# A gated cross-attention and block-quantized feed-forward layer: new step orders on all engines, and bias additions that wait for the last transposing DMA

## The chip, the cores and the metric

The kernel runs on the eight cores of one Trainium2 chip, with the same program on each and no traffic between them. A core has five engines that run their own instruction streams and meet only at semaphores: TensorE (matmuls and transposes into PSUM), VectorE, ScalarE (activations and their table loads), GpSimd (POOL in the profile) and SyncE (SP, which here only issues DMAs). All DMAs of a core share its 16 DMA engines. Those that SP issues go into one hardware queue (q1), those that GpSimd issues, all of them accumulating, into a software queue (q0). The metric is the device time in microseconds of the slowest core, and lower is better.

## What is computed

The input has 32 batches of 256 tokens of width 512; a core takes four batches, 1,024 tokens. `ctx` is a second input of the same shape, and both gates are one number each.

```
x = x + tanh(g_xattn) * (gelu_tanh(layernorm(x) @ ctx.T) @ ctx)      # per batch
h = gelu(bq(layernorm(x)) @ bq(w_fc).T + b_fc)                        # 512 -> 2048
x = x + tanh(g_ffn) * (bq(h) @ bq(w_proj).T + b_proj)                 # 2048 -> 512

bq(v):  for each block of 32 along the last axis
        e = floor(log2(max(abs(block)))); scale = 2 ** (e - 3)
        q = round(block / scale) * scale
```

## The kernel before, in words

A token tile is 128 tokens: eight tiles m = 0 to 7, two for each batch b = 0 to 3. The feed-forward part works on two halves g of four tiles (512 tokens), and on 16 hidden tiles t of 128.

Loads, all issued by SP in one written order: `x` of each batch (512 KB), `ctx` as `cols` and as `rows` (512 KB each a batch), `w_fc` in five pieces `fc_raw` (two of 512 KB, three of 1 MB), `w_proj` in four pieces of 1 MB (`proj_front`, `proj_tail`) and the two biases.

Attention: VectorE makes the statistics (stats1), GpSimd the reciprocal deviation (rstd_1), VectorE (tiles 0 to 3) or ScalarE (4 to 7) the normalised `xn` (norm1). TensorE transposes it (`turn("xn", m)`) into a ring of two PSUM banks, ScalarE copies it out (`copy`). `scores(b, half)` multiplies with `cols`, `gelu1(b)` makes `act1`, `mix(m)` multiplies with `rows`, and VectorE adds the result (residual1). Then the second layernorm: stats2, moments2, rstd_2 on GpSimd, norm2 on ScalarE.

Quantization of tokens: VectorE takes the block maxima of batch b (x_max), the steps (x_steps), and rounds (x_int, x_rounded) into `xq`. SP's `turn_x(b)` waits for that and transposes `xq` into `xqT` by a DMA.

Quantization of `w_fc`: ScalarE takes magnitudes of a loaded piece (magnitudes_fc), VectorE the maxima (fc_max) and a rounding constant (fc_magics), and `turn("fc", t)` on TensorE transposes a tile, adds the constant and takes it off again. `TURNS` lists the order of all turns, since they share the ring and the count of `copied`. For `w_proj`, ScalarE takes magnitudes, VectorE reduces them and fills `projT` with the rounding constant (proj_max, proj_other, proj_fill, one for each half of the columns), GpSimd's `add_proj(c)` issues an accumulating DMA that adds the raw piece, and VectorE takes the constant off again (proj_rounded).

Feed-forward: `fc(g, t)` is four matmuls of 128x512; `fc(g, 0)` waits for `xqT_in` of both batches of its half (`pe.wait_ge(xqT_in[2 * g + 1], 16)`). ScalarE makes `hid` (gelu) and its magnitudes, VectorE reduces these over all 16 tiles (hidden_max) to a rounding constant for each token (hidden_shift). The hidden values of half 0 are rounded by VectorE for the first four tiles (round_hidden) and by three accumulating DMAs for the rest: VectorE fills `hq` with the constant (fill_with_shift), GpSimd's `add_hidden(n)` adds `hid`. Half 1 is rounded by VectorE. TensorE sums the projection weights (block_sums, sixteen matmuls), which VectorE copies out (weight_sums). `project(g, n, m)` multiplies piece n of the hidden tiles for token tile m, `take_off_shift(g, m)` removes the constant.

Result: `gate_bias()` on GpSimd scales `proj_bias` with the gate, `add_bias(g)` issues an accumulating DMA of 1 MB that adds it to the four token tiles of half g of `x`. For half 0 ScalarE scales the product (result) and GpSimd's `add_result(m)` adds it to `x`; for half 1 VectorE adds it (residual2). SP stores each tile.

Nothing is scheduled by a planner here: the order on each engine is the written list of calls. GpSimd's DMAs are issued in the order of its list, and a call that waits holds all behind it.

## Time and profile before

| | us |
|---|---|
| time, median of 3 runs (lowest to highest) | 137.46 (137.04 to 138.02) |
| time of the profiled execution | 137.23 |
| span of its slowest core, core 3 | 135.4 |
| spans of the other cores | 132.6 to 135.0 |
| span of core 6 | 134.7 |
| TensorE busy, core 3 | 113.2 (84%) |
| VectorE busy | 91.0 (67%) |
| ScalarE busy | 80.3 (59%) |
| GpSimd busy | 26.2 (19%) |

The span runs from the first to the last instruction of a core; what lies between it and the time is before and behind the program. Matmuls overlap in the pipeline, so a busy TensorE is one that has work, not one at its peak. In the rows further on, L447 is the line of the fc matmuls, L430 of mix, L456 of block_sums, L235 of the transposing DMA, L315 of add_proj, L332 of add_bias, L321 of add_hidden, L930 of proj_fill, L869 of x_int and L673 of magnitudes_fc.

### The profile page before, as it was taken

Reading aid. Unit: us, or ns where it says so; the run is one execution under the profiler, and the core shown is the slowest. Engines: PE = TensorE matmul, PEld = TensorE weight load, DVE = VectorE, ACT = ScalarE, POOL = GpSimd, SP = SyncE. Lnnn points to the kernel's source line nnn. Section 1 sums busy time; section 2 is a strip of 40 time slices with the busy share of each in tenths; the row PEclk is TensorE's granted clock in tenths of the full one; section 3 lists DMA queues with packets and bytes.
Section 4 is the critical chain, followed back from the end, with each engine's and each line's share of the span. In section 5 each row is a group of like instructions: output and inputs, shape, how many; then the busy total and the mean of one; then the engine's idle time right before and its main releaser. Section 6 shows DMA issues by size and latency. Waiting matters only on the chain.

```text
span 135.4 us, 1743 instructions; the slowest of 8 cores (132.6 to 135.4 us)
## 1 busy us (share of the span) xinstructions
PE 113.2 (84%) x618; PEld 66.1 (49%) x618; DVE 91.0 (67%) x170; ACT 80.3 (59%) x108; POOL 26.2 (19%) x51
## 2 busy tenths in 40 slices
PE   0157769999999999999997602999999999999990
PEld 0147654785798776595432200344444444444430
DVE  1376282889889999889999990029940689990242
ACT  4025564677788698989899960628899911420000
POOL 2043300142050500360750000000370000360000
PEclk9999977999999999999999975799999999999998
DMA  3999999999999999299999996000099999299434
GB/s 108 225 309 212 380 305 371 307 369 306 356 308 148 302 332 206 43 120 136 129 127 126 184 164 103 0 0 5 0 129 134 139 158 193 38 175 253 191 119 184
DMA packets 11341, 25.03 MB, mean 185 GB/s; under 512 B 5060, under 2 KB 5060, under 8 KB 10436
## 3 DMA queue, kind: packets, MB, share of 16 engines
q1 hardware_dynamic: 8688, 18.10, 45.8%
q0 software_dynamic: 2640, 6.82, 34.6%
q8 instruction: 5, 0.08, 0.2%
q14 instruction: 4, 0.03, 0.1%
q10 hardware_dynamic: 4, 0.00, 0.0%
HBM read 14.95 MB, written 2.10 MB: 126 GB/s over the span
## 4 chain that ended last, share of the span: by engine, by line
PE 65%; DMA 17%; DVE 10%; issue 2%; SPq 1%; ACT 1%; DVEq 0%
PE ps_o L430 11%; PE ps_o L481 10%; DMA fc_raw<-w_fc_dram 9%; DMA xqT<-xq 8%; PE ps_h L414 8%; PE ps_h L447 6%; PE ps_t L481 5%; PE ps_t L447 5%; PE ps_h L481 5%; PE ps_t L394 4%; DVE xmax L851 3%; PE ps_o L456 3%; PE ps_t L396 2%; PE ps_t L395 2%; DVE pabs L909 2%
## 5 line engine op out<-in xcount | busy, mean ns | idle before, releaser
L447 PE MATMUL ps_h<-xqT,fcT 128*128 128x512 bf16 x64 | 16.6, 403 | 8.4 <-issue 7.2
L394 PE MATMUL ps_t<-eye,fc_raw 128*128 128x128 f32 x64 | 15.6, 284 | 1.9 <-issue 1.9
L430 PE MATMUL ps_o<-ctx,act 128*128 128x512 f32 x32 | 16.5, 642 | 0.0
L666 ACT ACTIVATE habs<-hid 128x1024 bf16<-128x1024 bf16 x16 | 16.3, 1066 | 0.0
L414 PE MATMUL ps_h<-norm,ctx 128*128 128x256 f32 (+1 forms) x80 | 16.2, 352 | 0.0
L447 PE MATMUL ps_t<-xqT,fcT 128*128 128x512 bf16 x64 | 15.3, 379 | 0.0
L481 PE MATMUL ps_o<-projT,hq 128*128 128x512 bf16 x64 | 14.8, 379 | 0.0
L447 PEld LDWEIGHTS ps_h<-xqT,fcT 128*128 128x128 bf16 x64 | 6.3, 103 | 17.3 <-issue 11.4
L656 ACT ACTIVATE hid<-ps_h,fc_bias 128x512 f32<-128x512 f32 x16 | 10.7, 692 | 6.4 <-PE ps_h L447 6.4
L396 PE MATMUL ps_t<-minus,fcmagic 128*128 128x128 bf16 x64 | 14.3, 224 | 0.0
L395 PE MATMUL ps_t<-eye,fcmagic 128*128 128x128 bf16 x64 | 14.3, 223 | 0.0
L414 PEld LDWEIGHTS ps_h<-norm,ctx 128*128 128x128 f32 x80 | 13.0, 202 | 1.1 <-ACT norm L630 0.2
L656 ACT ACTIVATE hid<-ps_t,fc_bias 128x512 f32<-128x512 f32 x16 | 10.8, 691 | 3.2 <-PE ps_t L447 3.2
L988 DVE TENSOR_TENSOR hq<-hid,hshift 128x1024 bf16<-128x1024 f32 (+2 forms) x9 | 11.5, 1340 | 0.0
L630 ACT CAST fcT<-ps_t 128x512 bf16<-128x512 f32 x16 | 9.1, 581 | 3.5 <-PE ps_t L396 3.5
L394 PEld LDWEIGHTS ps_t<-eye,fc_raw 128*128 128x128 f32 x64 | 9.2, 144 | 3.6 <-issue 3.3
L885 DVE TENSOR_TENSOR fcabs<-fcabs 128x512 bf16<-128x512 bf16 (+5 forms) x25 | 8.0, 321 | 3.7 <-ACT fcabs L673 3.0
L447 PEld LDWEIGHTS ps_t<-xqT,fcT 128*128 128x128 bf16 x64 | 6.3, 98 | 7.5
L481 PEld LDWEIGHTS ps_o<-projT,hq 128*128 128x128 bf16 x64 | 6.3, 98 | 7.5
L673 ACT ACTIVATE fcabs<-fc_raw 128x2048 bf16<-128x2048 bf16 (+1 forms) x5 | 7.8, 1570 | 3.1 <-DMA fc_raw<-w_fc_dram 3.1
L630 ACT COPY norm<-ps_t 128x512 f32<-128x512 f32 x8 | 4.5, 580 | 8.5 <-PE ps_t L385 8.5
L827 DVE SCALAR_TENSOR_TENSOR x<-ps_o,gate,x 128x512 f32<-128x512 f32 x8 | 6.0, 749 | 4.7 <-PE ps_o L430 4.6
(87 smaller groups left out, 185.2 us busy)
## 6 DMA issues: line engine op xcount, KB each, us to landing
fc_raw<-w_fc_dram SPq DMA_DIRECT2D x3, 1024.0 KB, 21.0
x<-x_dram SPq DMA_DIRECT2D x4, 512.0 KB, 7.9
ctx<-cols_dram SPq DMA_DIRECT2D x4, 512.0 KB, 19.1
ctx<-rows_dram SPq DMA_DIRECT2D x4, 512.0 KB, 19.8
proj_front<-w_proj_dram SPq DMA_DIRECT2D x2, 1024.0 KB, 26.5
proj_tail<-w_proj_dram SPq DMA_DIRECT2D x2, 1024.0 KB, 28.0
x<-proj_bias POOLq DMA_DIRECT2D x2, 1024.0 KB, 15.2
out_dram<-x SPq DMA_DIRECT2D x8, 256.0 KB, 2.1
```

The lines of the kernel that those rows point to most:

```text
L394: pe.matmul(out, fc_raw[:, n, k * P:(k + 1) * P], eye[:], is_transpose=True, start=True, stop=False)
L395: pe.matmul(out, magic, eye16[:], start=False, stop=False)
L396: mm = pe.matmul(out, magic, minus16[:], start=False, stop=True)
L414: mm = pe.matmul(ps_h[:, b % RING, c * S + tokens.start:c * S + tokens.stop], cols[:, b, k, c * P:(c + 1) * P], xnT[:, b % RING, k, tokens ...
L430: mm = pe.matmul(ps_o[:, m % (RING * MB), :], act1[:, b, c, (m % MB) * P:(m % MB + 1) * P], rows[:, b, c, :], start=(c == 0), stop=(c == F ...
L447: mm = pe.matmul(hidden_bank(t), fcT[:, t, k, :], xqT[:, GT * g:GT * (g + 1), k, :], start=(k == 0), stop=(k == KT - 1))
L481: mm = pe.matmul(result_bank(GT * g + m), hq[g][:, t, m * P:(m + 1) * P], projT[:, :, t, :], start=(g == 0 and t == 0), stop=(last and t = ...
L630: nc.scalar.copy(dst, src).then_inc(copied, 1)
L656: nc.scalar.activation(hid[g][:, t, :], hidden_bank(t), ACT.Gelu, bias=fc_bias[:, t:t + 1]).then_inc(gelu_done, 1)
L666: nc.scalar.activation(habs[:, c % RING, 2 * k:2 * k + 2, :], upper(hid[g][:, t:t + 2, :]), ACT.Abs).then_inc(habs_ready, 1)
L885: nc.vector.tensor_tensor(fcabs[:, t:end, :half], fcabs[:, t:end, :half], fcabs[:, t:end, half:2 * half], ALU.max).then_inc(fcmax_done, 1)
L988: nc.vector.tensor_tensor(hq[g][:, at, :], hid[g][:, at, :], hshift[g][:].unsqueeze(1).broadcast_to([P, at.stop - at.start, TOK]), ALU.add ...
```

## The change

No computation is added or removed. One wait is added: `add_bias(g)` on GpSimd now waits for the semaphore of the last transposing DMA, `turn_x(3)`, so that neither bias addition is issued ahead of its landing. Everything else is a new order of the same calls, on SP, GpSimd, TensorE, ScalarE and VectorE.

```diff
-TURNS = [("xn", 0), ("xn", 1), ("xn", 2), ("fc", 0), ("xn", 3), ("xn", 4), ("xn", 5), ("fc", 1), ("fc", 2),
-         ("fc", 3), ("xn", 6), ("xn", 7), ("fc", 4), ("fc", 5), ("fc", 6), ("fc", 7), ("fc", 8), ("fc", 9),
+TURNS = [("xn", 0), ("xn", 1), ("xn", 2), ("fc", 0), ("xn", 3), ("fc", 1), ("fc", 2), ("xn", 4), ("fc", 3),
+         ("xn", 5), ("xn", 6), ("xn", 7), ("fc", 4), ("fc", 5), ("fc", 6), ("fc", 7), ("fc", 8), ("fc", 9),
...
@@ SP @@
             load_cols(0)
-            load_x(2)
             load_fc(0)
             load_fc(1)
             load_rows(0)
+            load_x(2)
             load_fc(2)
             load_cols(1)
+            load_x(3)
             load_rows(1)
-            load_x(3)
...
+            load_cols(3)
             load_fc(4)
-            load_cols(3)
             load_proj(0)
             load_proj(1)
-            load_proj_bias()
+            load_proj(2)
             load_rows(3)
-            load_proj(2)
             load_proj(3)
             turn_x(1)
+            turn_x(0)
+            load_proj_bias()
             load_fc_bias()
-            turn_x(0)
             turn_x(2)
             turn_x(3)
...
@@ GpSimd, add_bias @@
                 pool.wait_ge(x2n_ready, MT)
+                pool.wait_ge(xqT_in[B - 1], 16)
                 pool.dma_start(x[:, GT * g:GT * (g + 1), :], proj_bias[:].unsqueeze(1).broadcast_to([P, GT, D]),
@@ GpSimd @@
             rstd_2(1)
-            gate_bias()
-            add_proj(0)
             rstd_2(2)
             add_proj(1)
+            rstd_2(3)
+            add_proj(0)
+            add_proj(3)
             add_proj(2)
-            rstd_2(3)
-            add_proj(3)
+            gate_bias()
             add_bias(0)
+            add_bias(1)
             add_hidden(1)
             add_hidden(2)
             add_hidden(3)
-            add_bias(1)
             add_result(0)
+            add_result(1)
             add_result(2)
-            add_result(1)
             add_result(3)
@@ TensorE @@
             fc(1, 1)
-            block_sums()
             fc(1, 2)
...
             fc(1, 7)
+            block_sums()
...
@@ ScalarE @@
-            magnitudes(0, 5)
             gelu(1, 0)
...
             gelu(1, 2)
+            magnitudes(0, 5)
             gelu(1, 3)
+            magnitudes(0, 6)
+            magnitudes(0, 7)
...
@@ VectorE @@
             norm1(1)
             stats1(2)
-            stats1(3)
+            copy_gates()
             norm1(2)
...
             moments2(3)
             x_max(2)
             x_steps(2)
+            proj_max(1)
+            proj_other(1)
+            proj_fill(1)
             x_int(2)
...
             round_hidden(0, 0)
+            weight_sums()
```

Three places of it as the engines have them. First the head of SP's queue. Before, behind the first two loads of x and that of cols 0 (the row with ctx<-cols_dram), x 2 comes ahead of the first two pieces of w_fc:

```order
L212 DMA x<-x_dram 128x1024 x2
L215 DMA ctx<-cols_dram 128x1024
L212 DMA x<-x_dram 128x1024
L222 DMA fc_raw<-w_fc_dram 128x1024 x2
L218 DMA ctx<-rows_dram 128x1024
L222 DMA fc_raw<-w_fc_dram 128x2048
L215 DMA ctx<-cols_dram 128x1024
```

And now:

```order
L212 DMA x<-x_dram 128x1024 x2
L215 DMA ctx<-cols_dram 128x1024
L222 DMA fc_raw<-w_fc_dram 128x1024 x2
L218 DMA ctx<-rows_dram 128x1024
L212 DMA x<-x_dram 128x1024
L222 DMA fc_raw<-w_fc_dram 128x2048
L215 DMA ctx<-cols_dram 128x1024
```

The two small pieces of w_fc and rows 0 have moved ahead by one load of x, which now stands behind rows 0.

Second, GpSimd from an add_proj of the first half on to the hidden additions (the rows with rstd and shift are rstd_2(3)). Before (projT<-proj_front and proj_tail are add_proj, x<-proj_bias is add_bias):

```order
L315 DMA projT<-proj_front 128x2048 [waits pfill_done]
L315 DMA projT<-proj_tail 128x2048 [waits pfill_done]
L304 TENSOR_SCALAR rstd<-mv 128x2 [waits mv2_done]
L306 TENSOR_TENSOR rstd<-rstd,power 128x2 [waits eps2_done]
L307 TENSOR_SCALAR shift<-mv 128x2
L310 TENSOR_TENSOR shift<-shift,rstd 128x2 [waits negated2,rstd2_done]
L315 DMA projT<-proj_tail 128x2048 [waits pfill_done]
L332 DMA x<-proj_bias 128x4x512 [waits x2n_ready,bias_ready]
L321 DMA hq_53<-hid_50 128x2048 [waits hq_filled] x3
L332 DMA x<-proj_bias 128x4x512 [waits x2n_ready,bias_ready]
```

And now:

```order
L315 DMA projT<-proj_front 128x2048 [waits pfill_done]
L304 TENSOR_SCALAR rstd<-mv 128x2 [waits mv2_done]
L306 TENSOR_TENSOR rstd<-rstd,power 128x2 [waits eps2_done]
L307 TENSOR_SCALAR shift<-mv 128x2
L310 TENSOR_TENSOR shift<-shift,rstd 128x2 [waits negated2,rstd2_done]
L315 DMA projT<-proj_front 128x2048 [waits pfill_done]
L315 DMA projT<-proj_tail 128x2048 [waits pfill_done] x2
L326 TENSOR_SCALAR proj_bias<-proj_bias,gate 128x512 [waits gate_ready,proj_bias_in]
L333 DMA x<-proj_bias 128x4x512 [waits xqT_in3,x2n_ready,bias_ready] x2
L321 DMA hq_53<-hid_50 128x2048 [waits hq_filled] x3
```

The last rstd_2 stands between the two additions of the first half, the two of the tail stand together, the scaling of the bias stands behind them, and both bias additions, each with the new wait for xqT_in3, stand ahead of the three hidden additions.

Third, VectorE around the filling of the second half of projT (the row with projT<-pshift is proj_fill(1), the row with xq<-x2n is x_int(2)). Before:

```order
L846 TENSOR_SCALAR pshift<-pexp 128x256 [waits pboth_done]
L930 COPY projT<-pshift 128x4096 [waits fcexp_done,pshift_done]
L832 BN_STATS bn<-x 128x6 [waits x2_ready]
L837 BN_AGGR mv<-bn 128x2 [waits bn2_done] x2
L851 TENSOR_REDUCE xmax<-x2n 128x32 [waits x2n_ready]
L842 TENSOR_SCALAR xexp<-xmax 128x32 [waits xmax_done]
L859 TENSOR_SCALAR xstep<-xexp 128x32 [waits xexp_done]
L861 TENSOR_SCALAR xinv<-xstep 128x32 [waits xstep_done]
L869 TENSOR_TENSOR xq<-x2n,xinv 128x1024 [waits xqT_in0,xinv_done]
```

And now:

```order
L862 TENSOR_SCALAR xinv<-xstep 128x32 [waits xstep_done]
L910 TENSOR_TENSOR pabs<-pabs 128x8x256 [waits pabs_ready]
L910 TENSOR_TENSOR pabs<-pabs 128x4x256 [waits pmax_done]
L910 TENSOR_TENSOR pabs<-pabs 128x2x256 [waits pmax_done]
L910 TENSOR_TENSOR pabs<-pabs 128x256 [waits pmax_done]
L913 TENSOR_SCALAR pexp<-pabs 128x256 [waits pmax_done]
L919 COPY pother<-pexp 64x256 [waits pmask_done]
L920 COPY pother<-pexp 64x256
L923 TENSOR_TENSOR pexp<-pexp,pother 128x256 [waits pother_done]
L847 TENSOR_SCALAR pshift<-pexp 128x256 [waits pboth_done]
L931 COPY projT<-pshift 128x4096 [waits fcexp_done,pshift_done]
L870 TENSOR_TENSOR xq<-x2n,xinv 128x1024 [waits xqT_in0,xinv_done]
```

The statistics of the last tile, the moments and the maxima and steps of batch 2 have moved ahead of the reduction and the filling, which stand directly in front of x_int(2).

## Rows read from the trace of the kernel before

**Rows 1.** Timeline of TensorE, core 3: start us, us, line, operation, tiles, count, [idle before].
```profile
19.63 3.00 PE L430 MATMUL ps_o<-ctx,act 128*128 128x512 f32 x4
...
83.97 3.18 PE L447 MATMUL ps_h<-xqT,fcT 128*128 128x512 bf16 x8 [7.24 <-issue]
```

**Rows 2.** Chain that ended last, core 3: start us, us, what.
```profile
2.84 12.14 DMA fc_raw<-w_fc_dram
15.00 1.06 ACT fcabs L673
...
63.27 1.23 DVE projT L930
...
67.76 1.23 DVE xq L869
...
71.42 11.50 DMA xqT<-xq
...
87.15 3.45 PE ps_o L456 x16
...
132.15 0.75 DVE x L995
```

**Rows 3.** Timeline of SyncE, core 3 (the same columns).
```profile
2.11 0.69 SPq L212 DMA_DIRECT2D x<-x_dram  x1
...
71.42 2.41 SPq L235 DMA_TRANSPOSE xqT<-xq  x1
```

**Rows 4.** Chain that ended last, core 6.
```profile
core 6 of [0, 1, 2, 3, 4, 5, 6, 7], span 134.7 us
...
81.14 3.57 PE ps_h L447 x8
84.71 4.72 PE ps_o L456 x16
```

**Rows 5.** The page, the span in 40 slices: granted TensorE clock.
```profile
PEclk9999977999999999999999975799999999999998
```

**Rows 6.** Timeline of GpSimd, core 3.
```profile
64.80 0.86 POOL L315 DMA_DIRECT2D projT<-proj_tail  x1 [4.56 <-DVE projT L930]
...
67.46 0.91 POOL L315 DMA_DIRECT2D projT<-proj_tail  x1 [0.24 <-issue]
69.36 1.30 POOL L332 DMA_DIRECT2D x<-proj_bias  x1 [0.98 <-ACT x2n L644]
96.97 2.62 POOL L321 DMA_DIRECT2D hq<-hid  x3 [26.30 <-DVE hq L977]
```

**Rows 7.** DMA issues, core 3: count, KB each, us to landing.
```profile
x<-x_dram SPq DMA_DIRECT2D x1, 512.0 KB, 9.6
...
projT<-proj_tail POOLq DMA_DIRECT2D x1, 512.0 KB, 6.2
...
projT<-proj_tail POOLq DMA_DIRECT2D x1, 512.0 KB, 7.7
...
x<-proj_bias POOLq DMA_DIRECT2D x1, 1024.0 KB, 12.7
...
xqT<-xq SPq DMA_TRANSPOSE x1, 5.0
```

**Rows 8.** DMA queues in 74:76, 76:78 (two) and 82:83: packets, MB, share.
```profile
q1 hardware_dynamic: 2, 0.00, 0.2%
...
q0 software_dynamic: 161, 0.33, 96.3%
q1 hardware_dynamic: 151, 0.04, 15.1%
...
q1 hardware_dynamic: 946, 0.23, 131.4%
```

**Rows 9.** Timeline of TensorE, core 6.
```profile
17.73 1.94 PE L430 MATMUL ps_o<-ctx,act 128*128 128x512 f32 x4
```

**Rows 10.** Timeline of GpSimd, core 6.
```profile
61.83 0.86 POOL L315 DMA_DIRECT2D projT<-proj_tail  x1 [4.56 <-DVE projT L930]
```

More of the change, by code:

```diff
@@ L496, in _ @@
             mix(1)
+            turn("fc", 1)
+            turn("fc", 2)
+            scores(1, 0)
             turn("xn", 4)
-            scores(1, 0)
+            scores(1, 1)
+            turn("fc", 3)
+            mix(2)
             turn("xn", 5)
-            scores(1, 1)
-            turn("fc", 1)
-            mix(2)
-            turn("fc", 2)
             mix(3)
-            turn("fc", 3)
+            turn("xn", 6)
             scores(2, 0)
-            turn("xn", 6)
             turn("xn", 7)
@@ L516, in _ @@
             turn("fc", 7)
+            mix(5)
             turn("fc", 8)
-            mix(5)
             turn("fc", 9)
@@ L559, in _ @@
             fc(1, 14)
-            project(0, 0, 3)
             project(0, 0, 0)
@@ L563, in _ @@
             project(0, 0, 1)
+            project(0, 0, 2)
+            project(0, 0, 3)
+            project(0, 1, 1)
             project(0, 1, 3)
-            project(0, 0, 2)
+            project(0, 1, 2)
             project(0, 1, 0)
-            project(0, 1, 2)
-            project(0, 1, 1)
+            project(0, 2, 0)
             project(0, 2, 3)
-            take_off_shift(0, 3)
-            project(0, 2, 2)
-            project(0, 2, 0)
+            take_off_shift(0, 0)
             project(0, 2, 1)
@@ L588, in _ @@
+            take_off_shift(0, 3)
+            take_off_shift(1, 3)
+            project(0, 3, 3)
+            project(1, 0, 3)
+            take_off_shift(1, 1)
+            project(1, 1, 3)
+            project(0, 3, 2)
+            project(1, 0, 1)
+            project(1, 1, 2)
+            project(1, 0, 0)
+            project(1, 2, 3)
+            project(1, 1, 1)
+            project(1, 2, 2)
+            project(1, 3, 2)
+            project(1, 2, 1)
             project(1, 1, 0)
+            project(1, 3, 3)
@@ L744, in _ @@
             copy("fc", 13)
-            norm2(4)
-            norm2(5)
+            gelu(0, 0)
             copy("fc", 14)
+            norm2(6)
             copy("fc", 15)
-            gelu(0, 0)
             gelu(0, 1)
+            norm2(7)
             gelu(0, 2)
+            gelu(0, 3)
             magnitudes(0, 0)
-            gelu(0, 3)
             gelu(0, 4)
-            norm2(6)
-            norm2(7)
+            magnitudes(0, 1)
             gelu(0, 5)
@@ L759, in _ @@
             gelu(0, 7)
-            magnitudes(0, 1)
             magnitudes(0, 2)
@@ L764, in _ @@
             gelu(0, 10)
+            magnitudes(0, 3)
             gelu(0, 11)
+            magnitudes(0, 4)
             gelu(0, 12)
@@ L794, in _ @@
             magnitudes(1, 4)
+            magnitudes(1, 5)
             gelu(1, 15)
-            magnitudes(1, 5)
             magnitudes(1, 6)
@@ L1021, in _ @@
             stats1(4)
+            x_max(0)
             fc_magics(2)
-            x_max(0)
+            x_steps(0)
             residual1(2)
-            x_steps(0)
             stats2(2)
@@ L1028, in _ @@
             stats2(3)
+            moments2(1)
             x_int(0)
-            moments2(1)
             fc_max(3)
+            fc_magics(3)
+            x_max(1)
+            x_steps(1)
+            x_int(1)
             x_rounded(0)
             fc_max(4)
-            x_max(1)
-            fc_magics(3)
-            x_steps(1)
-            x_int(1)
-            fc_magics(4)
             x_rounded(1)
@@ L1041, in _ @@
             stats2(4)
+            fc_magics(4)
+            residual1(5)
+            stats2(5)
+            moments2(2)
             proj_max(0)
-            residual1(5)
             proj_other(0)
-            stats2(5)
+            residual1(6)
             proj_fill(0)
-            residual1(6)
-            moments2(2)
+            stats2(6)
             residual1(7)
-            stats2(6)
-            proj_max(1)
-            proj_other(1)
-            proj_fill(1)
             stats2(7)
@@ L1063, in _ @@
             x_rounded(3)
+            hidden_max(0, 0)
             proj_rounded(0)
-            hidden_max(0, 0)
+            hidden_max(0, 1)
             proj_rounded(1)
-            hidden_max(0, 1)
             hidden_max(0, 2)
-            weight_sums()
             hidden_max(0, 3)
```

104 lines of the change are left out of this document (45 added, 59 removed).

## The prediction

> **What bounds the kernel now.** I read the page's slices first, then the chain that ended last, then the timeline of each engine, and last the queues of the DMA. The slowest core is core 3. Its profiled span is 135.4 us and the execution took 137.23 us, so 1.83 us lie around the span; the sums below are made against 137.23, which is 0.23 under the median of 137.46.
>
> TensorE works without a hole from the first weight turn to the end, but for one place. The last fc tile of the first half ends at 76.7, and the first of the second half, fc(1, 0), starts at 83.97 after 7.24 us of idleness [rows 1]. What it waits for is on the chain: x_rounded(2) ends at 71.4 on VectorE, turn_x(2) is issued, and it is under way for 11.5 us [rows 2]; turn_x(3) is issued 2.4 us behind it [rows 3] and lands just before fc(1, 0). From there to 132.15 the chain is TensorE, with no wait in it [rows 2]. Call the start of fc(1, 0) s. The end is s + 48.2 + the tail of the last addition and store; every microsecond off s is one off the time, as long as nothing in that run begins to wait.
>
> Core 6 (134.7 us) matters nearly as much. Its s is 81.14, 2.8 earlier, but its span is only 0.7 shorter. The first eight matmuls take 3.57 us there and the sixteen of block_sums 4.72, where core 3 takes 3.18 and 3.45 [rows 1, 2, 4]. At the 216 ns a matmul that block_sums shows on core 3, eight take 1.73. So the low clock after the idle stretch, granted at half (1.2 of 2.4 GHz) in the slice from 81 to 85 [rows 5], costs 1.5 us on core 3 and 1.8 + 1.3 = 3.1 on core 6. The forecast must be made for both cores.
>
> **What the change does at s.** Three things hold the two transposes. (1) When VectorE has xq ready. (2) What else is on the DMA engines. POOL issues the adds of projection halves at 64.8 (lands 6.2 later, at 71.0) and at 67.5 (7.7 later, at 75.2), then add_bias(0) at 69.36, landing 12.7 later, at 82.1 [rows 6, 7]. (3) Their own time: with nothing of the software queue beside it a transpose took 5.0 us [rows 7].
>
> In 74 to 76 the hardware queue moved 2 packets, though turn_x(2) was issued at 71.42; so a transpose's packets start some 3 to 4.5 us after its issue. From 76 to 78 it moved 151 packets and the software queue 161; once the bias add was through, it moved 946 in one microsecond [rows 8]. So the transposes crawl beside the add and land 1.8 us behind it (83.9 against 82.1). The Trainium skill, DMA: Bandwidth & Descriptors, Queues, rings and completion order, says that each DMA engine goes round between the queues that have work, a packet at a time; with that the trace agrees (151 to 161). It speaks against half of the change: any add takes its turns, so the adds of the projection weights hold the transposes as the bias did, and by the rule, too, only what is queued behind those adds is won.
>
> Taking add_bias away leaves add_proj as what must end first. These adds are moved too: proj_fill(1) now stands behind stats2(7), moments2(3), x_max(2) and x_steps(2). That stretch lasts from 64.50, the end of the fill, to 67.76, the start of x_int(2), in the trace, 3.26 us [rows 2]. The same move takes nothing from x_rounded(2) and (3), since fill and x work are the same instructions in another order on a VectorE that is busy throughout.
>
> **What the change does in front of it.** fc_raw 0 changes places with x 2 in the load queue, and rows 0 and x 2 come behind fc_raw 1. x 2 was issued at 2.1 and took 9.6 us (lands 11.7); fc_raw 0 was issued at 2.84 and took 12.14 (lands 15.0) [rows 2, 3, 7]. The magnitudes follow at once and take 1.06 [rows 2]; the first matmul of mix(0) comes at 19.63 on core 3 [rows 1], 4.6 behind the landing, and at 17.73 on core 6 [rows 9].
>
> After the change fc_raw 0 lands in x 2's slot, 11.7, or up to half of the 3.3 between the slots later, 13.4. With the same 4.6 behind it mix(0) would start at 16.3 to 18.0. It also needs act1, so the magnitudes of fc_raw 1 (landing in the old slot of fc_raw 0, 15.0, and 1.06 long) and gelu1(0) behind them: no earlier than 16.6. So mix(0) starts at 16.6 to 18.0, a gain of 1.6 to 3.0 on core 3. I take 2.9: core 3 also had the low clock here (four matmuls of mix(0) in 3.00, against 1.94 on core 6 [rows 1, 9]), and the shorter pause should spare some of it. Core 6, which had no such loss, gets 1.8.
>
> Behind that, TensorE had no hole until 76.7 but short waits for gelu, so the gain travels on if nothing new waits. I walked the new orders with the old durations, load by load. cols 1 is at its old place in the sum of bytes, x 3 comes one load earlier, rows 1 later by one, cols 3 before fc_raw 4, and every consumer comes behind its load. VectorE, which stood waiting for the first mix results, follows, and x_rounded(2) moves from 71.4 to about 68.5 on core 3. The waits that I find, at turns fc 10 and fc(0, 2), are 0.2 and 0.3 us and lie ahead of an idle stretch. They cost nothing while that stretch lasts.
>
> **The sum.** Core 3: proj_fill(1) and its add come 3.3 later and 2.9 earlier, so the first add is issued at 65.2 and lands at 71.4, the second 4.2 behind it (75.2 less 71.0 before), at 75.6. The transposes are issued at 68.5 and 70.9. They land 1.8 behind the last add, as before, plus what they could not yet move. They had some 5 us beside the add before and have 2 now; at 75 packets a microsecond that lacks 225, a quarter of a microsecond at the free rate. I allow 1.0, since the free rate is reached late. That is 78.4, against 75.9 at the least (issue of turn_x(3) and 5.0); I take 78.4, and s 0.1 behind it. s falls by 5.5, and the span to 129.9.
>
> Core 6 issues its first add of that half at 61.83 [rows 10]: now at 61.8 + 3.3 - 1.8 = 63.3, landing at 69.5 and 73.7, transposes 2.8 later, s = 76.6 with the same 0.1. That is 4.5 less, span 130.2. Core 6 is then the slowest: 130.2 + 1.83 = 132.0 us.
>
> The clock is left out of this sum. TensorE still stands idle from about 73.8 to 78, so I keep the 1.5 to 3.1 us. The Trainium skill, TensorE: Matmul & The Clock Gate, Part 1, says that the engine falls back to half clock when left idle and comes back with work; by it the loss stays as long as the pause does. The trace agrees: the half clock is granted behind the idle stretch and nowhere else but in the front [rows 5]. If the pause became too short for that, up to 3.1 us would come on top.
>
> **What the rest costs, and why nothing.** block_sums moves behind fc(1, 7), and the project and take_off_shift steps are shuffled: same matmuls, in a run with no wait. ScalarE's magnitudes(0, 5) to (0, 7), three of 1.06, now stand behind gelu(1, 2) and (1, 3), so they end at about s + 8.3. Before, hidden_max(0, 3) stood behind weight_sums, which waited for the end of block_sums at 90.6 [rows 2], and began at about s + 7.3. That is 1.0 later against s; the three hidden adds are issued at s + 14.0 instead of s + 13.0 (96.97 [rows 6]). An add of this size took 6.2 alone and 4.2 more for one behind another [rows 6, 7], so they land at s + 20.2, 24.4 and 28.6. TensorE asks for them at s + 22.2, 25.7 and 29.8 (1.5 of clock, sixteen fc tiles of 0.86, 3.45 of sums, then 4, 8 and 12 project steps of 0.86 with the shifts). Covered, by 1.2 at the least; without that cover the excess counts in full.
>
> Both bias adds are now queued at s + 0.1, ahead of those. add_bias(0) held the queue for 6.9 us before (75.2 to 82.1), half of that with the transposes. Two of them at 6.9 are through by s + 15.7, and the hidden add behind them lands by s + 20.0 at the latest: nothing.
>
> **Rivals.** (a) The front gains nothing, because the first loads come no earlier when all eight cores read. Then the add is issued 3.3 later and only add_bias is saved: core 6 s = 61.8 + 3.3 + 6.2 + 4.2 + 2.8 + 0.1 = 78.4, 2.7 less; time 133.8. Core 3 gains as much (81.4), which makes 135.4 - 2.6 + 1.83 = 134.6. For it: loads of half a megabyte land 9.6 to 12.1 us after their issue [rows 2, 7], so the queue is full, and an order makes none of them faster.
>
> (b) The transposes are slow by themselves, not because of the add. They keep their 11.5 us [rows 2], s falls by the front's 1.8 on core 6, time 134.7. Against: the 5.0 us landing and the jump to 946 packets.
>
> (c) Slower. The two bias adds block the software queue, and the hidden adds come late. At 12.7 us each (their issue-to-landing [rows 7]) the queue is free at s + 25.4, the first hidden add lands at s + 29.6, 7.4 behind TensorE's need: 132.0 + 7.4 = 139.4 us. It costs from some 18 us for the pair on and eats the whole gain, 5.2, at some 23; the 12.7 holds 5.8 of waiting for the projection adds, which speaks against.
>
> **How the numbers follow.** The forecast has 66 in 100, (a) 15, (b) 14, (c) 5. The point is the first one's 132.0. The low end takes in the clock that may come back (2 to 3 us), the high end (a) and (b): 129.4 to 135.0. A difference under 1%, 1.4 us, can't be told from none. (a) and (b) lie 2.6 to 3.6 us under the profiled time, but an error of a microsecond or two there reaches into it, so a quarter of their 29 goes to "same": faster 0.88, same 0.07, slower 0.05.
>
> **What would show it.** mix(0) at 16.6 to 17.5 instead of 19.6, for the front. The landing of the transposes 5 to 9 us after issue, not 11.5, and s 4 to 6 lower: the bias. No idle TensorE behind s, and POOL's bias adds issued right at s. Wrong would be: a new wait of TensorE for hq, a projection add that lands after 77, or a wait for loads between 20 and 50.

## The result, and the profile after

The changed kernel takes 132.42 us in the median of 4 runs (131.96 to 133.55). The kernel before takes 137.69 us (137.04 to 138.02, 4 runs). The ratio is 0.9635 [0.9562, 0.9708], 5.3 us less. The predicted time was 132.0. In four of the runs below some executions were disturbed on one die (one of four at 138.48 us, one of five each at 134.39 and 130.00, two of four at 129.15); the medians are over all of them, the ratios over the others, whose medians are 138.36, 134.27, 129.97 and 128.80, and the last has too few for an interval.

The page of the changed kernel shows its slowest core, which is core 7 now. First the span and TensorE's granted clock over 40 slices:

```profile
span 130.2 us, 1743 instructions; the slowest of 8 cores (128.1 to 130.2 us)
...
PE   0159999999999999999999119999999999999990
...
PEclk9999999999999999999999965899999999999999
```

The dip of the clock in the front, 77 in [rows 5], is gone. The one behind the pause is still there. The timeline of TensorE, for core 3 (which answers to [rows 1]) and then for core 7:

```profile
core 3 of [0, 1, 2, 3, 4, 5, 6, 7], span 129.4 us
...
16.77 1.94 PE L431 MATMUL ps_o<-ctx,act 128*128 128x512 f32 x4
...
77.21 3.57 PE L448 MATMUL ps_h<-xqT,fcT 128*128 128x512 bf16 x8 [5.47 <-DMA xqT<-xq]
```

```profile
core 7 of [0, 1, 2, 3, 4, 5, 6, 7], span 130.2 us
...
17.24 1.94 PE L431 MATMUL ps_o<-ctx,act 128*128 128x512 f32 x4
...
77.61 3.57 PE L448 MATMUL ps_h<-xqT,fcT 128*128 128x512 bf16 x8 [5.42 <-DMA xqT<-xq]
80.98 2.63 PE L448 MATMUL ps_t<-xqT,fcT 128*128 128x512 bf16 x8
...
124.45 2.32 PE L482 MATMUL ps_t<-projT,hq 128*128 128x512 bf16 x10
```

On core 3 mix(0) starts 2.9 us earlier and at the full clock (four matmuls in 1.94, not 3.00), and the start of fc(1, 0), called s as in the prediction, 6.8 us earlier. TensorE still stands 5.4 to 5.5 us ahead of it. The timeline of GpSimd on core 7 (as [rows 6]) and that of SyncE (as [rows 3]):

```profile
64.66 1.74 POOL L315 DMA_DIRECT2D projT<-proj_tail  x2 [5.23 <-DVE projT L931]
...
78.11 2.64 POOL L333 DMA_DIRECT2D x<-proj_bias  x2 [10.98 <-DMA xqT<-xq]
92.64 2.65 POOL L321 DMA_DIRECT2D hq<-hid  x3 [11.89 <-DVE hq L978]
```

```profile
67.93 7.97 SPq L235 DMA_TRANSPOSE xqT<-xq  x2
```

The bias additions stand behind the transposes, as ordered. The transposes now share the engines with the tail's two additions alone. Three answers of the DMA view for core 7: the issues in 66 to 69, those in 71.5 to 75, and the queues from 73 to 74 (as [rows 7, 8]; queues: packets, MB, share):

```profile
projT<-proj_tail POOLq DMA_DIRECT2D x1, 512.0 KB, 10.1
xqT<-xq SPq DMA_TRANSPOSE x1, 8.5
...
xqT<-xq SPq DMA_TRANSPOSE x1, 7.1
...
q0 software_dynamic: 29, 0.11, 105.2%
q1 hardware_dynamic: 29, 0.01, 5.6%
```

Packet for packet again in this microsecond, 29 to 29, with the second addition under way. It landed at about 75.3 (VectorE's proj_rounded on core 7 waited for it until then), and the last transpose was there at 77.5.

### The profile page after: what moved, and what is told of

It is laid out like the page before. It is cut to its first block, busy times and chain, and to the rows that moved or that the text cites. A ratio compares the mean times of both kernels' runs of the same rounds, so it can differ in the third digit from the quotient of the medians.

```text
span 130.2 us, 1743 instructions; the slowest of 8 cores (128.1 to 130.2 us)
## 1 busy us (share of the span) xinstructions
PE 113.6 (87%) x618; PEld 66.9 (51%) x618; DVE 91.4 (70%) x170; ACT 80.6 (62%) x108; POOL 27.2 (21%) x51
## 4 chain that ended last, share of the span: by engine, by line
PE 68%; DVE 18%; DMA 9%; issue 2%; POOL 1%; DVEq 0%; POOLq 0%
PE ps_h L415 12%; PE ps_o L482 11%; PE ps_o L431 8%; PE ps_h L448 7%; PE ps_t L448 6%; DMA xqT<-xq 5%; PE ps_t L482 5%; PE ps_h L482 5%; DVE pabs L910 4%; PE ps_t L386 4%; DMA x<-x_dram 4%; PE ps_t L395 3%; DVE xmax L852 3%; PE ps_o L457 3%; DVE xq L870 2%
## 5 line engine op out<-in xcount | busy, mean ns | idle before, releaser
L415 PE MATMUL ps_h<-norm,ctx 128*128 128x256 f32 (+1 forms) x80 | 17.2, 370 | 0.0
L448 PE MATMUL ps_t<-xqT,fcT 128*128 128x512 bf16 x64 | 16.0, 392 | 0.2 <-ACT fcT L631 0.2
L431 PE MATMUL ps_o<-ctx,act 128*128 128x512 f32 x32 | 15.4, 603 | 0.0
L415 PEld LDWEIGHTS ps_h<-norm,ctx 128*128 128x128 f32 x80 | 14.0, 219 | 1.1 <-ACT norm L631 0.2
L953 DVE TENSOR_TENSOR habs<-habs 128x1024 bf16<-128x1024 bf16 x6 | 4.1, 691 | 11.8 <-ACT habs L667 11.8
L482 PE MATMUL ps_t<-projT,hq 128*128 128x512 bf16 x32 | 8.9, 379 | 0.0
```

Source lines behind the costliest of these rows:

```text
L415: mm = pe.matmul(ps_h[:, b % RING, c * S + tokens.start:c * S + tokens.stop], cols[:, b, k, c * P:(c + 1) * P], xnT[:, b % RING, k, tokens ...
L431: mm = pe.matmul(ps_o[:, m % (RING * MB), :], act1[:, b, c, (m % MB) * P:(m % MB + 1) * P], rows[:, b, c, :], start=(c == 0), stop=(c == F ...
L448: mm = pe.matmul(hidden_bank(t), fcT[:, t, k, :], xqT[:, GT * g:GT * (g + 1), k, :], start=(k == 0), stop=(k == KT - 1))
L482: mm = pe.matmul(result_bank(GT * g + m), hq[g][:, t, m * P:(m + 1) * P], projT[:, :, t, :], start=(g == 0 and t == 0), stop=(last and t = ...
```

## The experiments

A ratio is to runs of the kernel before on the same chip. The runs were made on several chips, where the kernel before took 136.7 to 137.7 us in the median, so a difference between the medians of two runs is good to about 1 us only. Where nothing else is said, readings are of core 7. "Tail additions" are the two additions of projection half 1 on GpSimd.

**The change taken apart.** The kernel before, with only the wait:

```diff
                 pool.wait_ge(x2n_ready, MT)
+                pool.wait_ge(xqT_in[B - 1], 16)
                 pool.dma_start(x[:, GT * g:GT * (g + 1), :], proj_bias[:]...
```

> The kernel before with the added wait alone: both bias additions wait for the last transposing DMA, every order as before. Theory Q (software-queue work ahead of the transposes sets their landing): on core 3 the projection adds land at 75.2 as before, turn_x(3) is issued at 73.9 and can't land before 78.9 (the 5.0 us of rows 7), so fc(1, 0) starts at 78.5 to 79.5 instead of 84.0, some 5 us of the gain of 5.3 come from this line alone, time 132.5 to 133.5. Theory T (the transposes are slow by themselves): fc(1, 0) stays within 1 us of 84, time 136.5 to 137.7. Theory F (the gain is that of the front and the orders): also no change.

Measured: 128.54 us (127.28 to 129.06), ratio 0.9334 [0.9281, 0.9386]. The wait alone gives 8.7 us, more than the whole change. All the new orders together cost 3.9 us on top of it. Theory Q had the direction and fell some 4 us short: on core 3, s came at 75.78 where 78.5 to 79.5 was expected, and the clock, which the expectation left out, came back. The timeline of TensorE in this run, and the DMA view's issues in 69 to 72 and 71.5 to 75:

```profile
74.15 1.89 PE L448 MATMUL ps_t<-xqT,fcT 128*128 128x512 bf16 x8
77.06 1.89 PE L448 MATMUL ps_h<-xqT,fcT 128*128 128x512 bf16 x8 [1.02 <-issue]
78.78 3.62 PE L457 MATMUL ps_o<-projT,minus 128*128 128x512 bf16 x16
...
121.52 2.32 PE L482 MATMUL ps_t<-projT,hq 128*128 128x512 bf16 x10
```

```profile
xqT<-xq SPq DMA_TRANSPOSE x1, 5.2
...
xqT<-xq SPq DMA_TRANSPOSE x2, 4.5
```

s is 77.06, against 77.61 in the changed kernel. What differs is TensorE's side. Here it reached the end of fc(0, 15) at 76.04 and stood 1.02 us, and its first eight matmuls took 1.89. There it was done at 72.19, stood 5.42 and took 3.57. From s to the start of the last ten matmuls are 44.46 us here and 46.84 there. So of the 3.0 us between the spans (127.2 and 130.2), 0.55 is s and 2.4 lies behind s, where the matmuls are the same and only the clock and the order differ. The eight cores together say the same: the mean s is 75.5 here and 76.7 there, the mean pause 1.0 and 5.3, and behind s every core here took 44.46 and the cores there 46.5 in the mean.

The orders without the wait (add_bias(1) back behind the hidden additions), and then with both bias additions ahead:

```diff
-                pool.wait_ge(xqT_in[B - 1], 16)
             add_bias(0)
-            add_bias(1)
             add_hidden(1)
             add_hidden(2)
             add_hidden(3)
+            add_bias(1)
```

> The changed kernel without the added wait, and with the second bias addition back behind the three hidden additions as before, so that one bias addition stands ahead of the transposes as in the kernel before. Theory Q: the projection adds land at 75.2, the bias addition 5 to 7 us behind it, the transposes 1.8 to 2.3 behind that: fc(1, 0) at 82 to 84 instead of 77.6, time 137 to 139, so that the orders alone give nothing. Theory T and theory F: fc(1, 0) stays at 77 to 78, time 132 to 133.

Measured: 138.48 us, ratio 1.0080 [1.0055, 1.0106], as theory Q had it; s is 83.59 on core 3. Alone, the new orders gain nothing.

```diff
-                pool.wait_ge(xqT_in[B - 1], 16)
```

> The changed kernel without the added wait and nothing else, so that both bias additions (twice 1 MB) are in the software queue ahead of the transposes. Theory Q: about 5 us more than with one of them ahead, fc(1, 0) at 87 to 89, time 142 to 144. Theory T and theory F: 132 to 133, like the changed kernel.

Measured: 144.67 us, ratio 1.0542 [1.0513, 1.0570], 0.7 above the range of theory Q. The timelines of GpSimd and TensorE:

```profile
64.95 1.74 POOL L315 DMA_DIRECT2D projT<-proj_tail  x2 [5.22 <-DVE projT L930]
67.72 2.64 POOL L332 DMA_DIRECT2D x<-proj_bias  x2 [0.30 <-POOL proj_bias L326]
```

```profile
90.19 3.57 PE L447 MATMUL ps_h<-xqT,fcT 128*128 128x512 bf16 x8 [17.69 <-DMA xqT<-xq]
```

One bias addition in front of the transposes costs 5.9 us (138.36 less 132.42), the second 6.3 more. On core 3, s goes from 77.21 to 83.59 and to 88.28. That is a dose and its answer: each megabyte added ahead holds the transposes some 5 to 6 us.

The changed kernel with the load of x 2 back ahead of fc_raw 0:

```diff
             load_cols(0)
+            load_x(2)
             load_fc(0)
             load_fc(1)
             load_rows(0)
-            load_x(2)
```

> The changed kernel with the load of x 2 back ahead of the two small pieces of w_fc, as before; every other order is the changed one. Theory Q with the front as I worked it out: fc_raw 0 lands 1 to 2 us later, mix(0) starts 1 to 2 us later, VectorE and the adds of the projection weights follow, fc(1, 0) is 1 to 2 us later, time 133.4 to 134.4. The rival (the order of loads moves no landing that matters): within 0.3 us of the changed kernel.

Measured: 134.39 us (133.42 to 136.59), ratio 0.9780 [0.9733, 0.9826], 2.0 us more than the changed kernel. mix(0) starts at 18.15 instead of 17.24, and the tail additions at 65.57 instead of 64.66. So the new order of loads does bring something, and it travels to the additions undiminished. Core 7 shows less of it than the others: over the eight cores mix(0) comes 1.3 us later in the mean, the additions and s 1.9 (s 78.50 against 76.65), and the time shows that.

**What the pause costs.** The changed kernel with 22 matmuls put into the pause, whose results nothing reads:

```diff
+            def keep_busy(count):
+                pe.wait_ge(x2_ready, MT)
+                for n in range(count):
+                    pe.matmul(ps_o[:, 0, :], fcT[:, n % HT, n % KT, :], xqT[:, :GT, n % KT, :], start=True, stop=True)
...
             fc(0, 15)
+            keep_busy(22)
             fc(1, 0)
```

> The changed kernel with 22 matmuls of 128x512 more on TensorE, ahead of fc(1, 0), whose results nothing reads. They need no late data and take some 4.8 us, just inside the pause of 5.42 us of the changed kernel's profile. Theory A (the low clock behind the pause comes from the pause, and costs 2 to 2.5 us: 3.57 against 1.89 us for the first eight turns and 3.62 against 3.62 afterwards, span less start 52.6 against 50.1 us): the start of fc(1, 0) stays at 77 to 78, the first eight turns take near 1.9 us instead of 3.57, and the time falls to 129.5 to 130.5 us. Theory B (the low clock comes from the load or the heat of the chip and not from the pause): the time stays at 132 to 133 us. A third outcome, the added work itself delays the start: 133 us or more, with fc(1, 0) starting later than 78.

Measured: 130.00 us, ratio 0.9469 [0.9423, 0.9515], 2.4 us less than the changed kernel, with more work: theory A. TensorE:

```profile
72.03 4.91 PE L490 MATMUL ps_o<-xqT,fcT 128*128 128x512 bf16 x22
77.66 1.89 PE L448 MATMUL ps_h<-xqT,fcT 128*128 128x512 bf16 x8 [0.71 <-issue]
79.38 1.89 PE L448 MATMUL ps_t<-xqT,fcT 128*128 128x512 bf16 x8
...
122.11 2.32 PE L482 MATMUL ps_t<-projT,hq 128*128 128x512 bf16 x10
```

s has not moved (77.66 against 77.61). The eight matmuls behind it are back at 1.89, and from s to the last ten are 44.45 us, the 44.46 of the wait alone, though the order behind s is the changed one. So the 2.4 us behind s are the low clock and nothing else, and the low clock comes from the pause.

**Whose lateness it is.** The changed kernel with the fill of projection 1 back ahead of stats2(7), on VectorE alone:

```diff
             residual1(7)
+            proj_max(1)
+            proj_other(1)
+            proj_fill(1)
             stats2(7)
             moments2(3)
             x_max(2)
             x_steps(2)
-            proj_max(1)
-            proj_other(1)
-            proj_fill(1)
```

> The changed kernel with one order taken back: the largest values of projection 1 and the fill of its scales stand ahead of stats2(7) again. Theory A (the changed kernel gives its front's gain away there and then pays for it in TensorE's clock): in the profile of the changed kernel the tail's additions were issued at 64.66 on core 7, some 3.3 us of VectorE's and ScalarE's work behind where they stood; now they are issued near 61.4 and land by 72, the transposes land some 4 us after their issue instead of 7 to 8, fc(1, 0) starts at 74 to 75.5 instead of 77.6 after a pause of 2 to 3 us instead of 5.4, and the clock falls less or not at all: 127 to 129.5 us. Theory B (my forecast's: the transposes' issue plus 5.0 sets the start, and the clock is lost whatever is done): the start moves by no more than 1 us and the clock is still low behind the pause: 131.5 to 132.5 us. Theory C (the transposes are slow beside the software queue's traffic wherever it stands): no gain, since the additions only move with them: 132 to 133 us.

Measured: 133.81 us (132.79 to 134.68), ratio 0.9725 [0.9654, 0.9796], 1.4 us worse than the changed kernel, though the intervals of the two ratios overlap (0.9654 to 0.9796 here, 0.9562 to 0.9708 there). It is not faster, and none of the three theories had this. GpSimd's timeline and ScalarE's, and TensorE's:

```profile
61.70 0.19 POOL L304 TENSOR_SCALAR rstd<-mv 128x2 f32<-128x2 f32 x1 [6.24 <-DVE mv L838]
...
64.09 2.04 POOL L315 DMA_DIRECT2D projT<-proj_tail  x2
```

```profile
63.22 0.81 ACT L645 ACTIVATE x2n<-x,shift,rstd 128x512 f32<-128x512 f32 x1 [4.99 <-POOL shift L310]
63.94 0.57 ACT L631 CAST fcT<-ps_t 128x512 bf16<-128x512 f32 x1
```

```profile
64.65 3.57 PE L448 MATMUL ps_t<-xqT,fcT 128*128 128x512 bf16 x8 [5.28 <-ACT fcT L631]
```

The fill was done at 60.8, but GpSimd's order has rstd_2(3) ahead of the additions, so it stood until 61.7 for the very statistics that had been put behind the fill. ScalarE stood 4.99 us for the result, with a weight copy behind it, and TensorE 5.28 for that copy. Its low clock was over by the end of fc(0, 15) at 78.69. A second pause, 1.82 us, lay ahead of s (80.50), and behind it the clock was full (44.46 to the last ten). The place of the fill on VectorE, of rstd_2(3) on GpSimd and of norm2(6) on ScalarE is one decision. The same edit the other way round, on the kernel with the wait:

```diff
             stats2(6)
-            proj_max(1)
-            proj_other(1)
-            proj_fill(1)
             stats2(7)
             moments2(3)
             x_max(2)
             x_steps(2)
+            proj_max(1)
+            proj_other(1)
+            proj_fill(1)
```

> The kernel before with the wait on the last transposing DMA, and one order of the change besides: the largest values and the fill of projection 1 behind x_steps(2). The wait alone ran in 128.54 us. Theory A (this one order is what makes the changed kernel slower than its wait alone): the additions of the tail are issued 3.3 us later, the transposes lie beside them, fc(1, 0) starts at about 80 instead of 77, the pause is 4 us or more instead of 1.0 and the clock falls behind it: 132.5 to 134 us. Theory B (the loss comes from the new orders at the front, the loads of x above all): no more than 1 us slower than the wait alone, 128.5 to 129.5 us. Between the two, 130 to 132 us: the order costs its 3.3 us in part and TensorE's clock holds.

Measured: 135.03 us (134.08 to 135.55), ratio 0.9830 [0.9767, 0.9894]: 6.5 us for one order, more than expected, and by another way. TensorE:

```profile
71.47 1.86 PE L448 MATMUL ps_h<-xqT,fcT 128*128 128x512 bf16 x4 [5.27 <-ACT hid L657]
```

Here rstd_2(3) stood behind the late addition, and ScalarE behind rstd_2(3). TensorE's pause fell within fc(0, ...), and s, at 80.20, had none ahead of it. Neither run tells what the fill's place itself is worth, so both were made again with the partners moved too. First, for the early fill in the changed kernel:

```diff
             add_proj(1)
-            rstd_2(3)
             add_proj(0)
             add_proj(3)
+            rstd_2(3)
             add_proj(2)
...
             gelu(0, 4)
             magnitudes(0, 1)
+            norm2(6)
+            norm2(7)
```

(with the three lines of the fill moved as above, and both norm2 taken from their places ahead of gelu(0, 1) and gelu(0, 2)).

> The changed kernel with the fill of projection 1 ahead of stats2(7) again, this time with its partners on the other two engines: rstd_2(3) behind add_proj(3) on GpSimd, and the last two normalizations of x behind gelu(0, 4) on ScalarE, as in the kernel before. In the first form of this test GpSimd still stood in rstd_2(3) until 61.7, the additions were issued at 64.1 as before, and ScalarE waited 4.99 us for that result with a copy of weights behind it, so that TensorE stood 5.28 us. Theory A (the front's gain of 1.4 to 2 us can reach TensorE if the tail's additions go early): additions issued near 61 on core 7, the last transposes issued near 69.3 (70.7 with the wait alone, less the front's 1.4) and landed by 74.5, a pause of 2 to 3 us in which the clock falls a little: 127 to 129 us. Theory B (TensorE's start is set by something else that the new front does not move): start of fc(1, 0) at 76.5 or later, 130 us or more.

Measured: 129.15 us; against the 136.71 of before on its chip that is a ratio of 0.945. TensorE:

```profile
75.29 2.45 PE L448 MATMUL ps_h<-xqT,fcT 128*128 128x512 bf16 x8 [2.90 <-DMA xqT<-xq]
77.53 3.06 PE L448 MATMUL ps_t<-xqT,fcT 128*128 128x512 bf16 x8
...
121.44 2.32 PE L482 MATMUL ps_t<-projT,hq 128*128 128x512 bf16 x10
```

As theory A had it, at the edge of its range: the tail additions go out at 60.59, s is 75.29, the pause 2.90, and the way to the last ten matmuls 46.15, 1.7 above the 44.46 at full clock. The other cores show that the length of such a pause alone doesn't settle its price: cores 3 and 6 kept the full clock behind 2.96 and 2.81 us (44.46), while five others lost 1.5 to 1.7 us behind 2.65 to 2.88. Then the late fill with its partner, in the kernel before with the wait:

```diff
             add_proj(1)
-            add_proj(2)
             rstd_2(3)
+            add_proj(2)
             add_proj(3)
```

> The kernel before with the wait, and the fill of projection 1 behind x_steps(2) as in the changed kernel, with GpSimd's rstd_2(3) put ahead of add_proj(2) so that nothing waits behind the late additions for it (in the first form ScalarE stood 5.39 us for it, and TensorE 5.27). Theory A (in this place the late fill lays the additions beside the last transposes, which then land 7 to 8 us after their issue; the front of before reaches the end of fc(0, 15) only at 76): the start of fc(1, 0) at 77.5 to 78.5 on core 7, as in the changed kernel, with a pause of 1.5 to 2.5 us and little or no low clock: 129 to 130.5 us. Theory B (lateness of the fill costs its own 3.3 us): 132 us or more. Theory C (it costs nothing): 128 to 129 us with a pause of 1 us.

Measured: 136.01 us (134.64 to 136.80), ratio 0.9936 [0.9894, 0.9978]. Theory B, and more: 7.5 us above the wait alone. TensorE:

```profile
82.03 3.57 PE L448 MATMUL ps_h<-xqT,fcT 128*128 128x512 bf16 x8 [6.61 <-issue]
```

The tail additions are issued at 68.98 and VectorE gets the second at 79.74, the transposes land 2.3 us later, and TensorE, done at 75.42, waits 6.61 and pays the clock (46.83 to the last ten). I had set s from the changed kernel's, at 77.5 to 78.5; but the old front is late on VectorE as well, so fill, additions and s all come some 4 us later than in the changed kernel. One partner was still left behind. x_max(2) now stands ahead of the fill, and VectorE waited there for ScalarE's norm2:

```profile
60.90 1.89 DVE L852 TENSOR_REDUCE xmax<-x2n 128x32 f32<-128x1024 f32 x1 [1.68 <-ACT x2n L645]
```

So the fill ended 4.9 us later than with the wait alone (68.68, 63.82), and not 3.3, and the 7.5 us are not the price of its place alone.

**Taking the collision away.** The changed kernel with the rounding of x for groups 2 and 3 ahead of the fill, and its followers adjusted:

```diff
             x_steps(2)
-            proj_max(1)
-            proj_other(1)
-            proj_fill(1)
...
             x_rounded(3)
             hidden_max(0, 0)
+            proj_max(1)
+            proj_other(1)
+            proj_fill(1)
             proj_rounded(0)
             hidden_max(0, 1)
-            proj_rounded(1)
...
             fill_with_shift()
+            proj_rounded(1)
```

(GpSimd: add_bias(1) behind the hidden additions; TensorE: block_sums and project(0, 0, 0) behind fc(1, 15); x_rounded(2) directly behind x_int(2).)

> A version built from the readings: the changed kernel with the rounding of x for groups 2 and 3 ahead of the tail's additions of projection 1 on VectorE and ScalarE, proj_rounded(1) behind the fills of the hidden layer, the second bias addition back behind the hidden additions on GpSimd, and the block sums and the first projection behind fc(1, 15) on TensorE. Theory A (only the transposes' data and the additions' traffic held TensorE back): the transposes are issued some 4 us earlier and land before the software queue's additions start, at about 70, TensorE reaches fc(1, 0) at about 72 with no pause and keeps the full clock, and the end moves by the same: 124.5 to 127 us. Theory B (the projection's tail, now some 4 us later, is late for those who read it, so the stall only moves behind): a pause of 2 us or more at the projections or at the hidden layer's turns, and 128 to 132 us. Theory C (the transposes lie beside the additions of projection 0 whatever the order, and need 7 to 8 us): 131 to 133 us.

Measured: 125.66 us (125.50 to 126.61), ratio 0.9170 [0.9115, 0.9226]: theory A. This beats the changed kernel by 6.8 us and the wait alone by 2.9. The clock's line of its page, and the timelines of SyncE, GpSimd and TensorE:

```profile
PEclk9999999999999999999999999999999999999999
```

```profile
61.06 5.83 SPq L235 DMA_TRANSPOSE xqT<-xq  x2
```

```profile
71.82 1.74 POOL L315 DMA_DIRECT2D projT<-proj_tail  x2 [12.48 <-DVE projT L931]
72.94 1.92 POOL L326 TENSOR_SCALAR proj_bias<-proj_bias,gate 128x512 f32<-128x512 f32 x1
75.15 1.32 POOL L333 DMA_DIRECT2D x<-proj_bias  x1 [0.30 <-POOL proj_bias L326]
```

```profile
72.54 1.89 PE L448 MATMUL ps_h<-xqT,fcT 128*128 128x512 bf16 x8 [0.43 <-ACT hid L657]
```

The transposes are issued 7 us earlier and are through by 69, before the tail additions go out. The additions, 7 us later than in the changed kernel, hold nobody up. TensorE stands 0.43 us, for ScalarE. The same kernel without the wait:

```diff
-                pool.wait_ge(xqT_in[B - 1], 16)
```

> The run of 125.66 us without the wait on the last transposing DMA. There GpSimd's first bias addition was issued at 75.15 us, 0.30 us after its operand, and had nothing to wait for. Theory A (the wait is worth 8.7 us only where the transposes are late, and nothing once they land before the projection's tail is ready): 125.3 to 126.2 us. Theory B (the wait is worth something by itself, whatever the order): 127 us or more.

Measured: 125.94 us (125.64 to 126.57), ratio 0.9199 [0.9139, 0.9258]; theory A. The wait that was worth 8.7 us is worth nothing that can be measured here. And with the old orders in front, the other ones adjusted alike:

```diff
             stats2(6)
-            proj_max(1)
-            proj_other(1)
-            proj_fill(1)
             stats2(7)
...
             x_rounded(3)
-            proj_rounded(0)
             hidden_max(0, 0)
-            proj_rounded(1)
+            proj_max(1)
+            proj_other(1)
+            proj_fill(1)
+            proj_rounded(0)
...
             fill_with_shift()
+            proj_rounded(1)
             round_hidden(0, 0)
```

(norm2(6) and norm2(7) ahead of gelu(0, 0); rstd_2(3) ahead of add_proj(2); weight_sums behind round_hidden(0, 0).)

> The orders of the kernel before up to stats2(6), with the wait, and from there the idea of the run of 125.66 us: the rounding of x for groups 2 and 3 ahead of the projection's tail, proj_rounded(1) behind the fills, block sums and the first projections behind fc(1, 15). It tells the new front apart from the rest. Theory A (the front is worth what TensorE's start shows, 1.4 to 2 us, once nothing behind it holds TensorE back): no pause at fc(1, 0), 127 to 128 us, 1.3 to 2.3 us more than with the new front. Theory B (the front is worth nothing here either): 125.5 to 126.3 us. Theory C (the old front's copies and normalizations collide with the new order, a pause ahead of fc(1, 0) or within fc(0, ...)): 129 us or more.

Measured: 130.70 us (130.17 to 131.68), ratio 0.9548 [0.9470, 0.9626]. The number is theory C's, but there is no pause ahead of fc(1, 0) and none of weight in fc(0, ...). s is 75.41, against 72.54: the new front is worth 2.9 us at s, more than the 2.3 that theory A allowed. The rest lies behind s: 48.08 us to the last ten matmuls against 45.46 (118.00 less 72.54), in small waits such as these two, for work of ScalarE and VectorE whose old order doesn't fit here:

```profile
81.53 1.04 PE L448 MATMUL ps_h<-xqT,fcT 128*128 128x512 bf16 x4 [1.01 <-ACT hid L657]
...
96.30 7.93 PE L482 MATMUL ps_o<-projT,hq 128*128 128x512 bf16 x36 [0.98 <-DVE wsum L941]
```

**Put side by side**, all with the wait, medians in us (of runs on several chips), and of core 7 the pause ahead of fc(1, 0) and the loss behind s (what the start of the last ten matmuls less s is above 44.46):

| the tail's fill | orders of before elsewhere | orders of the change elsewhere |
|---|---|---|
| early, as before | 128.54 (pause 1.02, loss 0) | 129.15 (2.90, 1.7) |
| late, as changed | 136.01 (6.61, 2.4) | 132.42 (5.42, 2.4) |
| behind the rounding of x | 130.70 (none, 3.6 in waits) | 125.66 (0.43, 1.0 in waits) |

Going to the new orders gains 3.6 us, 5.0 us or nothing that can be told, by where one fill stands. The eight cores together say why for the first row: the mean s is the same (75.5 and 75.4), but TensorE is ready for it earlier, stands 2.8 us instead of 1.0, and loses 1.2 us of clock in the mean. In the last two rows the mean s falls by 3.6 (80.3, 76.7) and by 2.8 (74.5, 71.7). The 136.01 also holds the 1.68 us for norm2.

## Why the prediction was right, and where not

**The total held, and the mechanism at s.** s fell by 5.1 us on core 6 (76.03 now), within the 4 to 6 that was written, and by 6.8 on core 3, above it: 77.21 for a predicted 78.5. Of these 1.3 us, 0.7 is the last tail addition, which landed at 74.9 and not 75.6 (the first went out at 64.19, and not 65.2), and 0.6 the transposes behind it. The first tail addition of core 6 was issued at 63.35, predicted 63.3. The transposes landed 8.5 and 7.1 us after their issue, in the 5 to 9 foreseen, and tied to the last addition, which VectorE got at 73.75 on core 6 (73.7 in my sum) and at 74.92 on core 3 (75.6): 2.2 us behind it on core 7 here, 2.1 with the wait alone (74.8 and 76.9), 1.9 with the early fill (73.3 and 75.2), 2.3 with the late one. The 2.8 of my sum was 0.6 too much. By their dose of about 6 us for each bias addition the runs also show that the bias addition was what held the transposes; that rules out rival (b).

**The front gained what was taken.** On core 3 mix(0) went from 19.63 to 16.77, 2.86 for my 2.9, and kept the clock; on core 6 it went from 17.73 to 15.54, 2.2 for my 1.8. Taking back one load cost 2.0 us. Rival (a) is out. TensorE gained more than that behind mix(0): I had it idle from about 73.8 on core 3, and it was done with fc(0, 15) at 71.74, 5.0 us earlier than before. That made the pause longer than I had reckoned, 5.47 us and not 4.2 to 4.7.

**Nothing was hurt behind s.** TensorE has no wait there. The hidden additions are issued at s + 15.0 on core 7 and s + 14.6 on core 3 where I had 14.0, still covered. Rival (c) did not come: the pair of bias additions is out of the way in time, though it costs 12 us where it stands ahead of the transposes.

**The slowest core came out by chance.** I worked out cores 3 and 6: spans of 129.9 and 130.2. They measured 129.4 and 128.5. Core 6's error is the clock: I kept its 3.1 us, but from s to the last ten matmuls it now takes 46.31 us, 1.9 over 44.46, and before 47.41, 3.0 over. Core 3, for which I kept 1.5, lost 2.0 (46.44). The core that set the time, core 7 at 130.2, I hadn't worked out.

**The step that was wrong, though the sum came out, is how I shared out the gain.** I priced the late fill at 3.3, set the front's 2.9 against it, and treated the low clock as something that stays whatever is done. Each is nearly right in this kernel, and the sum comes out. What I didn't do is price the wait with the old orders. There s is 77.06 as well, but TensorE is busy until 76.04, the pause shrinks to 1.02 us and the clock holds: 128.54. The front's gain and the fill's delay nearly cancel on VectorE (the tail additions go out at 64.11 there and 64.66 in the changed kernel), yet TensorE, done 3.9 us earlier (72.19), takes that as longer idleness, and the idleness costs 2.4 us of clock. "The clock is left out of this sum" hid the largest part of what the orders do. That 132.0 met 132.42 is in part luck: the 8.7 us that the wait gives by itself and the 3.9 us that the orders take back are neither of them terms of my sum, which has only about what is left of the two. My bound that the clock might come back for 2 to 3 us was right in size, as the filled pause shows; only, it was the change's own doing that it did not.

**Left open.** What of the 2.6 us behind s in the run with the old front belongs to which of the moved steps wasn't tried. Nor was any order behind s varied alone. The changed orders' loss with the early fill (129.15 against 128.54, on two chips, without an interval) may be nothing. And why one core keeps its clock over a pause of 2.96 us and another loses it over 2.65 isn't shown.

## What to carry to other kernels

When a wait takes load off a queue, price it alone first, and for both sides of the meeting point: the data's arrival, and when the engine that needs it is ready. To make the ready side earlier while the data stays late only lengthens a pause, and here a pause of 5.1 to 5.5 us cost 1.3 to 2.6 us on top, one of some 2.8 up to 1.7. And move a step with its partners on the other engines: an addition on GpSimd, a statistic on GpSimd and a normalization on ScalarE all hang on where VectorE's fill stands, and moving it alone cost 6.5 us in one direction, and in the other gained nothing. Best of all, see whether the two transfers need to meet at all; with the small, urgent one first, the wait was no longer needed.

## What the runs showed of the hardware

On core 7 TensorE kept its full clock over a pause of 1.02 us (eight matmuls in 1.89 behind it) and over one of 1.82 (1.89 again; the fill early on VectorE alone), lost some after 2.90 (2.45, then 3.06), and ran at the low one after 5.42 (3.57, then 2.63). Over all cores, what a pause cost behind s was nothing or 1.5 to 1.7 us after 2.04 to 2.96 us (the two runs with the early fill in the changed kernel), 1.3 to 2.6 after 5.1 to 5.5 (the changed kernel), and still only 1.3 to 2.7 after 17.3 to 17.7 (both bias additions ahead): a longer pause didn't make the clock dearer. Work whose result nobody reads, put into the pause, kept the clock at full and saved 2.4 us. A bias addition of 1 MB ahead of the transposes cost the kernel 5.9 and 6.3 us. The last transpose was there about 2 us behind the last addition (1.8 to 2.3) in the traces in which both had been issued before that addition's end.
